# Scatter without accumulation: the accumulators travel with the gathered table rows

### What is the reference?

```python
src, dst = edge_index                       # past, future
x_past, x_future = x[src], x[dst]           # [E, 32]
fwd = mlp(concat([x_future, x_past, edge_attr_16]), W1f, b1f, W2f, b2f)   # 80 -> 64 -> 32, relu after both
bwd = mlp(concat([x_past, x_future, edge_attr_16]), W1b, b1b, W2b, b2b)
fwd_agg = segment_sum(fwd, dst)             # [N, 32]
bwd_agg = segment_sum(bwd, src)             # [N, 32]
x = layernorm(x + mlp(concat([fwd_agg, bwd_agg]), W1n, b1n, W2n, b2n))
```

### Which lines change?

Each of two DRAM tables `flows` has rows of 352 floats: five accumulators of 32, the node's features, five more accumulators. Slots 0 and 1 of the ring use the first table, slots 2 and 3 the second; even slots the left accumulators, odd slots the right ones, so each of the 20 pairs of slot and tile has an accumulator of its own. A gather now fetches from the tile's accumulator to the features in one piece (64 to 192 floats for each edge, 128 floats on average, where 32 were fetched). VectorE adds the combined messages onto the fetched accumulators, and a scatter without `compute_op` writes them back. A gather waits for the scatter of the same slot and tile one lap (four groups) earlier; gathers and scatters alternate in GpSimd's queue. ScalarE's queue zeroes the tables at the start of its program. The last stage reads whole rows of both tables in pieces of 512 nodes and adds twenty accumulators. The second map's bias is one matmul of 320 columns in place of five of 64. ScalarE's copy of the combined messages falls away.

```diff
-        back = [dram(f"back{t}", [NT + P, 32]) for t in range(T)]
+        XCOL, ROW = T * 32, (2 * T + 1) * 32
+        flows = [dram(f"flows{k}", [NT + P, ROW]) for k in range(RING // 2)]
...
+        def source_part(slot, t):
+            if slot % 2 == 0:
+                return t * 32, XCOL + 32, t * 32
+            return XCOL, XCOL + (t + 2) * 32, 0
...
# SyncE: the features go to both tables; the tables are read back whole
-                    sp.dma_start(table_rows(rows[stage + 1], lo, size, WIDTH[stage + 1]),
-                                 (row2 if stage == 1 else xn)[:, n % 2, 0:size // P, :]).then_inc(table_written[n % 2], 16)
...
+                        for table in flows:
+                            sp.dma_start(table_rows(table[:, XCOL:XCOL + 32], lo, size, 32), xn[:, n % 2, 0:size // P, :])\
+                              .then_inc(table_written[n % 2], 16)
...
-            for t in range(T):
-                sp.dma_start(back[t].rearrange("(p n) f -> p (n f)", p=P), S[:, 0:per]).then_inc(back_zero, 16)
...
+            def load_back(h, k, lo, size):
+                if h >= 2:
+                    sp.wait_ge(back_sum, past(h - 1))
+                for w, table in enumerate(flows):
+                    sp.dma_start(back_in[:, h % 2, w, 0:size // P, :], table_rows(table, lo, size, ROW)).then_inc(back_in_ld[h % 2], 16)
...
# GpSimd
-            def scatter(turn, first=False):
-                for t in () if first else range(T):
-                    pool.wait_ge(scattered[t], turn.g * 16)
...
-                for t in range(T):
-                    pool.indirect_dma_start(back[t][:, :], bass.IndirectOffsetOnAxis(ap=back_idx[:, slot, t:t + 1], axis=0),
-                                            comb[:, slot, t * 32:(t + 1) * 32], None, compute_op=ALU.add)\
-                        .then_inc(scattered[t], 16)
+            def source(turn, t, first):
+                slot, _, _ = turn.ring(3)
+                lo, hi, at = source_part(slot, t)
+                at += t * (T + 1) * 32
+                if not first:
+                    uses = turn.ring(3)[2]
+                    pool.wait_ge(scattered[slot][t], uses * 16)
+                    standing(pool)
+                pool.indirect_dma_start(xs3[:, slot, at:at + hi - lo], None, flows[slot // 2][:, :],
+                                        bass.IndirectOffsetOnAxis(ap=idx[:, slot, t:t + 1], axis=0), element_offset=lo).then_inc(gathered[slot], 16)
...
+            def scatter(turn, t):
+                slot = turn.ring(3)[0]
+                lo = t * 32 if slot % 2 == 0 else XCOL + (t + 1) * 32
+                pool.indirect_dma_start(flows[slot // 2][:, :],
+                                        bass.IndirectOffsetOnAxis(ap=back_idx[:, slot, t:t + 1], axis=0),
+                                        held(slot)[:, t, :], None, element_offset=lo).then_inc(scattered[slot][t], 16)
...
             def both(turn, first=False):
-                gather(3)(turn.near(lead))
-                scatter(turn, first)
+                ahead = turn.near(lead)
+                source_free(ahead)
+                mine, theirs = order(turn.ring(3)[0]), order(ahead.ring(3)[0])
+                for k in range(T):
+                    source(ahead, theirs[k], first)
+                    if k == 0:
+                        ready(turn)
+                    scatter(turn, mine[k])
+                pool.sem_inc(retired, 1)
...
# TensorE
+                pe.matmul(lin_ps, ones[:, :], b23[:, :], start=True, stop=False)
                 for t in range(T):
-                    pe.matmul(lin_ps[:, t * 64:(t + 1) * 64], hidden3[:, t * P:(t + 1) * P], w23[:, :], start=True, stop=False)
-                    last = pe.matmul(lin_ps[:, t * 64:(t + 1) * 64], ones[:, :], b23[:, :], start=False, stop=True)
+                    last = pe.matmul(lin_ps[:, t * 64:(t + 1) * 64], hidden3[:, t * P:(t + 1) * P], w23[:, :],
+                                     start=False, stop=(t == T - 1))
...
# ScalarE: the zeroing; comb_out is gone
+            for table in flows:
+                view = table.rearrange("(p n) f -> p n f", p=P)
+                for lo, n in ZEROS:
+                    act.dma_start(view[:, lo:lo + n, :], a["c_zero"].to_broadcast([P, n, ROW])).then_inc(flows_zero, 16)
...
-                act.activation(comb[:, slot, :], bank(5)[:, 0:T * 32], ACT.Copy).then_inc(slot_free[slot], 1)
...
# VectorE
+            def add_held(turn):
+                slot, lap, _ = turn.ring(3)
+                v.wait_ge(gathered[slot], lap * (16 * T) + 16 * T)
+                v.wait_ge(comb_mm, past(turn.g + 1))
+                v.tensor_tensor(held(slot), comb_ps, held(slot), ALU.add).then_inc(slot_free[slot], 1)
...
+                v.tensor_tensor(b[:, :, :, 0:XCOL], b[:, :, :, 0:XCOL], b[:, :, :, XCOL + 32:ROW], ALU.add)
+                v.drain()
+                b = b[:, :, :, 0:XCOL].rearrange("p w b (t f) -> p w b t f", t=T)
                 v.tensor_tensor(b[:, 0], b[:, 0], b[:, 1], ALU.add)
...
```

More of the change, by code:

```diff
@@ L71, in graph_kernel @@
     K = len(PIECES)
+    ZEROS = [(lo, min(NB, NT // P + 1 - lo)) for lo in range(0, NT // P + 1, NB)]
+    PARTS = [(k, at, min(STEP, lo + size - at)) for k, (lo, size) in enumerate(LAST) for at in range(lo, lo + size, STEP)]
     assert NT % STEP == 0 and NW * W <= NT and (NT * STEEP) ** 2 < 3.4e38 and G * E == a["src"].shape[0]
@@ L103, in dram @@
             return nc.dram_tensor(name, shape, dt, kind="Internal").ap()
-        rows = [a["x"], dram("rows1", [NT, 32]), dram("rows2", [NT, 35]), dram("rows3", [NT, 32])]
-        WIDTH = [32, 32, 35, 32]
+        rows = [a["x"], dram("rows1", [NT, 32]), dram("rows2", [NT, 35])]
+        WIDTH = [32, 32, 35]
         projected = dram("projected", [NT, P])
-        back = [dram(f"back{t}", [NT + P, 32]) for t in range(T)]
+        XCOL, ROW = T * 32, (2 * T + 1) * 32
+        flows = [dram(f"flows{k}", [NT + P, ROW]) for k in range(RING // 2)]
         base_d = dram("base_d", [G])
@@ L113, in graph_kernel @@
         S = sb("S", [P, NT])
-        AREA = max(NT, 10 * E + 2 * T * NB * 32, 10 * E + NT // 4 + NB * P)
+        AREA = max(NT, 10 * E + max(NT // 4 + NB * P, (RING * (T + 1) + 1) * XCOL + 32), NB * ROW + 2 * PIECE)
         arena = sb("arena", [P, AREA])
@@ L141, in graph_kernel @@
         proj_sb = [arena[:, lo:lo + NB * P].rearrange("p (b f) -> p b f", f=P) for lo in (RING * E, used[0] + NT // 4)]
-        back_in = part(2 * T * NB * 32).rearrange("p (r t b f) -> p r t b f", r=2, t=T, b=NB)
+        xs3_at = used[0]
+        xs3 = arena[:, xs3_at:xs3_at + RING * T * (T + 1) * 32].rearrange("p (r f) -> p r f", r=RING)
         used[0] = 0
+        back_in = part(NB * ROW).rearrange("p (r w b f) -> p r w b f", r=2, w=2, b=NB // 4)
+        total = part(2 * NB * 32).rearrange("p (r b f) -> p r b f", r=2, b=NB)
         nh = part(4 * STEP).rearrange("p (r q n) -> p r q n", r=2, q=2)
@@ L171, in graph_kernel @@
         back_tmp = sb("back_tmp", [P, 3, T])
-        comb = sb("comb", [P, RING, T * 32])
         msg3 = sb("msg3", [P, T, 64])
@@ L225, in graph_kernel @@
         w23 = sb("w23", [P, 64])
-        b23 = sb("b23", [1, 64])
+        b23 = sb("b23", [1, T * 64])
         ones = sb("ones", [1, P])
@@ L246, in graph_kernel @@
         zeroed = sem("zeroed")
-        back_zero = sem("back_zero")
+        flows_zero = sem("flows_zero")
         xT_in = sem("xT_in")
@@ L278, in graph_kernel @@
         index_ready, retired = sem("index_ready"), counter("retired")
-        scattered = sems("scattered", T)
+        scattered = [sems(f"scattered{slot}_", T) for slot in range(RING)]
         y_mm, yT_out, yn_mm = counter("y_mm"), counter("yT_out"), counter("yn_mm")
@@ L322, in wait_used, with written, source_row, held @@
             eng.wait_ge(slot_free[slot], past(lap + 1))
+        def written(n):
+            return sum(16 if m < 2 * K else 16 * len(flows) for m in range(n % 2, min(n, 3 * K), 2))
         def wait_tables(eng, stages):
-            n = stages * K
-            eng.wait_ge(table_written[0], past(16 * ((n + 1) // 2)))
-            eng.wait_ge(table_written[1], past(16 * (n // 2)))
+            for n in (stages * K, stages * K + 1):
+                eng.wait_ge(table_written[n % 2], past(written(n)))
+        def source_part(slot, t):
+            if slot % 2 == 0:
+                return t * 32, XCOL + 32, t * 32
+            return XCOL, XCOL + (t + 2) * 32, 0
+        def source_row(slot, t):
+            at = t * (T + 1) * 32 + (XCOL if slot % 2 == 0 else 0)
+            return xs3[:, slot, at:at + 32]
+        def held(slot):
+            lo = xs3_at + slot * T * (T + 1) * 32 + (0 if slot % 2 == 0 else 32)
+            return arena[:, lo:lo + T * (T + 2) * 32].rearrange("p (t f) -> p t f", t=T)[:, :, 0:32]
         def wait_projected(eng):
@@ L427, in store @@
                         sp.wait_ge(xn_ready, past(n + 1))
```

(139 more changed lines are left out.)

### What does the profiler show before the change?

The page is one execution under the profiler, slowest core; times in us unless marked ns, Lnnn a source line. Parts: engine busy times, 40 slices in busy tenths (PEclk is TensorE's granted clock), DMA queues, the critical chain, the costliest instruction groups (busy, mean ns, idle before and its releaser), DMA issues.

```text
span 22446.5 us, 327517 instructions
## 1 busy us (share of the span) xinstructions
PE 18144.2 (81%) x76454; PEld 14412.3 (64%) x76454; DVE 9959.9 (44%) x32772; ACT 5266.6 (23%) x14546; POOL 17027.9 (76%) x15653
## 2 busy tenths in 40 slices
PE   8999999877777776666666788888888888888886
PEld 5777777677777765555555566666666666666664
DVE  7888888633333336666666222222222222222222
ACT  5666666400000002222222111111111111111111
POOL 6777777677777777777777688888888888888885
PEclk9999999855555556556565555555555555555555
DMA  1111111111111112222222332323333232222333
GB/s 47 27 27 27 27 27 27 24 17 17 17 17 17 17 21 41 41 41 41 40 41 38 58 47 46 47 46 47 46 47 46 47 46 46 46 47 46 47 47 51
DMA packets 2117532, 834.22 MB, mean 37 GB/s; under 512 B 1612639, under 2 KB 1945888, under 8 KB 2116690
## 3 DMA queue, kind: packets, MB, share of 16 engines
q0 software_dynamic: 850000, 261.80, 13.0%
q1 hardware_dynamic: 1267490, 571.96, 10.1%
HBM read 759.45 MB, written 72.70 MB: 37 GB/s over the span
## 4 chain that ended last, share of the span: by engine, by line
POOL 41%; PE 23%; issue 20%; DMA 13%; DVEq 1%; DVE 1%; POOLq 1%; SPq 0%; ACT 0%; ACTq 0%
POOL xs L582 25%; POOL back L596 16%; PE ps L672 13%; DMA back<-comb,back_idx 8%; DMA xs<-rows,idx 5%; PE ps L814 4%; PE ps L684 3%; PE ps L659 2%; DVEq L1652 1%; DVE junk L1579 0%; POOLq L316 0%; PE ps L820 0%; SPq L491 0%; POOLq L298 0%; POOLq L590 0%
## 5 line engine op out<-in xcount | busy, mean ns | idle before, releaser
L582 POOL DMA_INDIRECT xs<-rows,idx x9375 | 9103.8, 971 | 2925.5 <-issue 2648.1
L596 POOL DMA_INDIRECT back<-comb,back_idx x3125 | 4911.3, 1572 | 960.9 <-issue 960.9
L582 POOL DMA_INDIRECT xs<-in_x,idx x3125 | 2955.1, 946 | 1285.7 <-issue 1252.8
L1773 DVE TENSOR_TENSOR arena<-arena,idx 128x640 f32<-128x640 int32 x625 | 516.3, 826 | 6519.2 <-PE ps L964 6519.2
L775 PE MATMUL ps<-onehot,arena 128*128 128x64 f32 (+1 forms) x12500 | 2747.1, 417 | 584.4 <-DVE arena L1517 584.4
L775 PEld LDWEIGHTS ps<-onehot,arena 128*128 128x128 f32 (+1 forms) x12500 | 2630.1, 324 | 734.6 <-DVE arena L1517 722.4
L672 PE MATMUL ps<-w,arena 65*128 65x256 f32 x6250 | 2896.5, 650 | 0.0
L672 PEld LDWEIGHTS ps<-w,arena 65*128 65x128 f32 x6250 | 1997.6, 332 | 654.6 <-DVE arena L1385 203.1
L944 PE MATMUL ps<-b,ones 1*128 1x64 f32 x6250 | 2129.2, 442 | 0.0
L943 PE MATMUL ps<-w,arena 128*128 128x64 f32 x6250 | 2038.5, 429 | 0.6 <-ACT arena L1239 0.6
L814 PE MATMUL ps<-ident,xs 128*64 128x128 f32 x6250 | 1414.8, 408 | 683.9 <-DMA xs<-rows,idx 683.3
(11 more groups left out here) (174 smaller groups left out, 22732.8 us busy)
## 6 DMA issues: line engine op xcount, KB each, us to landing
dst_row<-in_dst_tp SPq DMA_DIRECT2D x1250, 160.0 KB
arena<-in_src_tp SPq DMA_DIRECT2D x625, 320.0 KB
xs<-rows,idx POOLq DMA_INDIRECT x9375
arena<-in_featT SPq DMA_DIRECT2D x625, 80.0 KB
xs<-in_x,idx POOLq DMA_INDIRECT x3125
back<-comb,back_idx POOLq DMA_INDIRECT x3125, 3.0
idx<-in_src SPq DMA_DIRECT2D x2500, 2.5 KB
arena<-in_attrT SPq DMA_DIRECT2D x625, 40.0 KB
```

The costliest lines, as they stand in the source:

```text
L582: pool.indirect_dma_start(xs[:, slot, t * w:(t + 1) * w], None, rows[layer][:, :], bass.IndirectOffsetOnAxis(ap=idx[:, slot, t:t + 1], axi ...
L596: pool.indirect_dma_start(back[t][:, :], bass.IndirectOffsetOnAxis(ap=back_idx[:, slot, t:t + 1], axis=0), comb[:, slot, t * 32:(t + 1) * ...
```

### How fast was the old version?

| | us |
|---|---|
| time, median of 3 | 22442.06 |
| profiled execution / its span | 22448.51 / 22446.5 |
| PE busy | 18144.2 (81%) |
| GpSimd (POOL) busy | 17027.9 (76%) |
| VectorE (DVE) busy | 9959.9 (44%) |
| ScalarE (ACT) busy | 5266.6 (23%) |
| chain that ended last | POOL 41%, PE 23%, issue 20%, DMA 13% |
| of it: POOL gathers L582 / scatters L596 | 25% / 16% |
| granted TensorE clock, last layer | 0.50 |

### Did it help?

The edit saved 5.3% of the run time.

The kernel takes 21253.77 us (median of four runs, 21230.33 to 21262.54) where the kernel before took 22440.15 us on the same chip: 1,186 us less, ratio 0.947 with a 95% interval of 0.9459 to 0.9482. It is faster by 5.3%, and 524 us slower than the predicted 20,730 us.

What follows compares the result with a forecast made beforehand. GpSimd was taken to bound the last layer: 15.8 us per group falling to 12.8, 1,860 us in 625 groups. With 150 us added for zeroing and reading back, 22,442 - 1,860 + 150 = 20,730 us, range 20,450 to 22,100 us.

Steps and rivals of the forecast that it cites:

- GpSimd's transfers set the pace of the last layer: Last layer: five gathers and five accumulating scatters with their gaps fill the whole 15.8 us per group on GpSimd.
- The extra 0.59 us of a scatter is the price of adding: Last layer, GpSimd: plain scatters lose the extra 0.59 us, so a group takes 12.8 us, 3.0 us less.
- The strongest way to the other side: Last layer: writing 128 separate rows makes scatters cost 1.57 us; cycle stays 15.8 us, kernel 22,590 us; chance of slower 0.17.
- Wide gathers cost GpSimd nothing: Last layer, GpSimd: a wider gathered row was assumed to add no time, giving 10 x 1.283 = 12.8 us per group.
- The added waits for earlier scatters have passed, and VectorE has slack: Last layer: waits are for scatters a turn earlier and should have passed; VectorE takes over a short copy within its slack.
- TensorE falls just below GpSimd: Last layer: without its wait and with four bias matmuls gone, TensorE needs about 11.5 to 12 us per group.
- Zeroing 36 MB beside the first layer costs 50 us: Start of the kernel: zeroing the new tables runs beside the first layer and was given 50 us.
- Reading 36 MB of tables back in place of 8 MB costs 100 us more: Final stage, 146 us before: reading two tables of 1,408-byte rows was expected to add some 100 us.

### Why the kernel became faster, and by less than predicted

**The main cause.** GpSimd's queue sets the pace of the last layer, and a scatter that adds in the DMA occupies GpSimd for 1.57 us where a plain one takes 0.99. In the kernel before, with only the addition dropped (the sums of earlier groups are then left out of the result), the scatter fell from 1.572 to 0.990 us and the kernel from 22,399 to 20,959 us. TensorE then set the pace; with one bias matmul for five as well, the kernel took another 354 us less and GpSimd set it again. In the changed kernel, which has both, a group takes 13.0 us in place of 15.8, which is 1,722 us from the first to the last scatter. The kernel gained less than forecast mainly because clearing the new tables cost 446 us where 50 were given.

**GpSimd's transfers set the pace of the last layer: right.** Ten transfers with their gaps added up to the whole cycle before (15.8 us) and do so after (13.0 us), and TensorE waits for gathers in both. Shortening TensorE's program alone, with one bias matmul for five, gained nothing: it cost 325 us, because in nearly every group a gather then started in the first 0.4 us of VectorE's comparison of sources and took 1.43 us on average, and 0 us (ratio 0.9998) when three tiny operations ahead of the comparison let it start some 0.7 us later.

**The extra 0.59 us of a scatter is the price of adding: right.** The strongest way to the other side was that a scatter costs 1.57 us because it writes 128 separate rows. The plain scatter wrote the same 128 rows and took 0.990 us, so that is refuted.

**Wide gathers cost GpSimd nothing: right up to a small term.** The first five gathers of the last layer in the kernel after fetch 64, 96, 128, 160 and 192 floats per row (start, duration):

```profile
12855.69 0.95 POOL L630 DMA_INDIRECT arena<-flows,idx  x1 [36.12 <-DMA idx<-in_src]
12856.94 0.94 POOL L630 DMA_INDIRECT arena<-flows,idx  x1 [0.30 <-issue]
12858.19 0.99 POOL L630 DMA_INDIRECT arena<-flows,idx  x1 [0.30 <-issue]
12859.48 0.95 POOL L630 DMA_INDIRECT arena<-flows,idx  x1 [0.30 <-issue]
12860.73 0.94 POOL L630 DMA_INDIRECT arena<-flows,idx  x1 [0.30 <-issue]
```

Their width does not show, and neither does it over the whole layer: away from VectorE's comparison, the gathers of the five widths take 968, 968, 968, 970 and 970 ns in the median. In the steady state the mean is 1.00 us and not 0.98, the cycle 13.0 us and not 12.8, and the last layer gained 1,722 us where 1,860 were forecast. Transfers that start during VectorE's 0.82 us comparison are longer by up to 0.6 us in this trace and the others. In the kernel after, 427 transfers do, and together they take 98 us more than as many others, which is 0.16 us per group and most of the difference between 13.0 and 12.8.

**The added waits for earlier scatters have passed, and VectorE has slack: right.** From 14,000 to 19,000 us GpSimd never waits longer than 0.3 us for a scatter or for VectorE's addition, which is its usual gap between transfers.

**TensorE falls just below GpSimd: right in kind.** It was put at 11.5 to 12 us of work per group; 13.0 us less 1.8 us of waiting is 11.2 us. The merged bias was needed for it: in the kernel before, with plain scatters and the five bias matmuls of 64 columns, TensorE set the pace at 13.4 us; merging them then gained 354 us.

**Zeroing 36 MB beside the first layer costs 50 us: wrong, and this is the step that failed.** No row stood behind the 50 us, and it costs 446 us. The larger part is the source. The DMAs read one row of DRAM for all 25,856 rows that they write, and that ran at 72 GB/s with all DMA engines busy; from a row of zeros in SBUF the same DMAs ran at 346 GB/s, from 128 rows of DRAM at 313 GB/s, and either kernel took some 360 us less, 6.9% below the kernel before instead of 5.3%. The rest goes with the place. The zeroing did not run beside the first layer but ahead of it: ScalarE issued the 14 DMAs for 454 us (102 us when they read from SBUF), with its own work for the layer behind them in the queue. With the source in SBUF the first layer still ended 78 us late. Whether another queue would have hidden that is open, as no kernel moved the DMAs.

**Reading 36 MB of tables back in place of 8 MB costs 100 us more: right in kind**, 79 us measured.

The sum with the measured terms: -1,722 + 425 + 79 = -1,218 us, the difference of the two profiled spans (of the 446 us, 425 are left when the last layer's first scatter starts). Against the forecast, the last layer gave 138 us less, the start cost 375 us more and the end 21 us less: 492 of the 524 us by which the forecast was too low. The other 32 us lie between the two profiled runs and the medians. With plain scatters and the merged bias, and nothing else of the change, the kernel before, which then loses the sums of earlier groups, took 20,605 us (-1,794 us). The distance from there to the change is what keeping exact sums without adding in the DMA costs: the zeroing, the reading back, and 93 us more between first and last scatter (8,127 against 8,034 us).

### What carries over to other kernels?

When GpSimd's queue is the bound, count its indirect transfers and ask what each one does: adding in the DMA cost 0.58 us of GpSimd per transfer here, fetching up to six times as many bytes per row nothing that shows. Shorten the engine that follows as well, or it takes over, and then look again at what now starts at the same time. A bulk initialisation holds up whatever stands behind it in its queue (454 us here), so look at what that is; that another queue hides it was not tried here. Its source should be SBUF or many DRAM rows and not one.

### What was not expected of the hardware?

- Writing 36 MB of zeros with all DMA engines reading one 1,408-byte row of DRAM: 72 GB/s at full DMA occupancy; from 128 such rows 313 GB/s, from SBUF 346 GB/s.
- A gather or plain scatter of GpSimd that starts in the first 0.6 us of VectorE's comparison of two SBUF tiles (0.83 us) ends 0.81 to 0.86 us after that comparison, up to 1.6 us long instead of 0.95. The comparison itself is no longer when it starts during a transfer. In the kernel before with one bias matmul for five, this cost 325 us in all, and three extra tiny VectorE operations per group, ahead of the comparison, took the loss away.
- An accumulating scatter also lands later: 3.0 us from issue in the median in the kernel before, against 2.1 us for the plain one of the kernel after.
